# Local layers of a transformer block: another order of SyncE's transfers, and other orders and banks within a turn

## The diff under test

SyncE's turn now begins with `mix_v` of number s - 2 and `load_x`, then the store, and ends with the load of `resid` and the shift of `x_mid`, both of number s - 3; before it began with `mix_v` of s - 3 and had the shift ahead of the load of `resid`, and `load_x` last. Two waits of SyncE ahead of its first turn are gone. TensorE, VectorE, ScalarE and GpSimd get other orders within the turn, a number's parts may lie in the next turn, and banks 0 to 3 are given out in another way. No operation is added, taken away or changed in size.

```diff
--- before.py
+++ after.py
@@ -907,11 +907,11 @@
     out_stats, out_moments, out_done, stored = sem("out_stats"), sem("out_moments"), sem("out_done"), sem("stored")
     passed_sp, passed_dve, passed_pool = sem("passed_sp2"), sem("passed_dve2"), sem("passed_pool2")
 
-    X_AT, OUT_AT, H3_AT, DOWN_AT = 3, 2, 1, 2
-    QK_AT = ((1, 0, 1, 3), (3, 2, 3, 0))
-    TQ_AT, TK_AT, V_AT = (2, 2, 1, 2), (0, 0, 1, 3), (1, 2, 1, 0)
-    S_AT, PT_AT, W_AT = (4, 6, 4, 6), ((0, 3, 2, 2), (2, 0, 3, 1)), (3, 0, 3, 2)
-    GATE_AT, VALUE_AT = (1, 0, 3), (1, 2, 0)
+    X_AT, OUT_AT, H3_AT, DOWN_AT = 0, 3, 2, 0
+    QK_AT = ((1, 2, 0, 2), (0, 1, 0, 3))
+    TQ_AT, TK_AT, V_AT = (2, 3, 0, 1), (3, 2, 3, 0), (2, 1, 3, 2)
+    S_AT, PT_AT, W_AT = (4, 6, 4, 6), ((0, 1, 0, 2), (1, 3, 0, 3)), (2, 1, 0, 3)
+    GATE_AT, VALUE_AT = (1, 3, 1), (3, 2, 0)
@@ -970,27 +970,25 @@
             sp.dma_start(b2_l[:, :], b2[0].partition_broadcast(P)).then_inc(down_w, 16)
 
         def step(s, l):
-            mix_v(at(s, 3))
-            store_out(at(s, 7), layer_at(s, 7, l))
-            shift_mid(at(s, 4))
+            mix_v(at(s, 2))
+            load_x(at(s, 0))
+            store_out(at(s, 6), layer_at(s, 6, l))
             load_resid(at(s, 3), layer_at(s, 3, l))
-            load_x(at(s, 0))
+            shift_mid(at(s, 3))
 
         wait_apart(sp, y_taken, STEPS, passed_sp)
         load_small()
         load_attention()
-        wait_apart(sp, ln_done, 16 * NB, passed_sp)
-        wait_apart(sp, base_stored, 16 * NB, passed_sp)
         step(0, 0)
-        for s in range(1, 8):
+        for s in range(1, 7):
             step(s, 0)
-        with sp.Fori(8, NB) as s:
+        with sp.Fori(7, NB) as s:
             step(s, 0)
-        for s in range(NB, NB + 8):
+        for s in range(NB, NB + 7):
             step(s, 1)
-        with sp.Fori(NB + 8, LSTEPS) as s:
+        with sp.Fori(NB + 7, LSTEPS) as s:
             step(s, 1)
-        for s in range(LSTEPS, LSTEPS + 7):
+        for s in range(LSTEPS, LSTEPS + 6):
             step(s, 1)
         wait_apart(sp, stored, 16 * NB + 16, passed_sp)
 
@@ -1145,60 +1143,60 @@
-            turn_half(at(s, 2), 3, 1, ((at(s, 4), gelu_done, 3, 1), (at(s, 1), rope_done[0], 4, 3),))
-            turn_half(at(s, 2), 3, 0, ((at(s, 2), ptA_taken, 4, 3),))
-            weigh_v(at(s, 2), 2, ((at(s, 2), ptB_taken, 4, 3),))
-            weigh_v(at(s, 2), 3, ((at(s, 2), ptA_taken, 4, 4),))
-            project_v(at(s, 1), 0, ((at(s, 2), ptB_taken, 4, 4), (at(s, 1), rope_done[0], 4, 3),))
-            up_gate(at(s, 4), 1, ((at(s, 2), z_taken, 4, 2), (at(s, 5), gated_done, 3, 3),))
...
-            project_out(at(s, 2), layer_at(s, 2, l), 0, ((at(s, 0), rope_done[1], 4, 2), (at(s, 1), cq_taken, 4, 4), (at(s, 4), gated_done, 3, 2),))
-            project_out(at(s, 2), layer_at(s, 2, l), 1, ())
-            project_out(at(s, 2), layer_at(s, 2, l), 2, ())
-            project_qk(at(s, 0), 3, 1, ((at(s, 0), rope_done[0], 4, 2),))
-            project_qk(at(s, 0), 3, 0, ((at(s, 0), rope_done[1], 4, 3),))
-            project_out(at(s, 2), layer_at(s, 2, l), 3, ())
-            scores(at(s, 1), 2, ((at(s, 1), exp_done, 4, 1),))
-            turn_normed(at(s, 3), ((at(s, 0), rope_done[0], 4, 3), (at(s, 1), ck_taken, 4, 3), (at(s, 4), gated_done, 3, 1),))
-            turn_half(at(s, 1), 0, 0, ((at(s, 0), rope_done[1], 4, 4), (at(s, 4), gated_done, 3, 3),))
-            turn_half(at(s, 1), 0, 1, ((at(s, 2), mid_done, 1, 1), (at(s, 0), rope_done[1], 4, 2),))
-            scores(at(s, 1), 3, ((at(s, 1), exp_done, 4, 2),))
-            down(at(s, 4), layer_at(s, 4, l), 0, ((at(s, 1), ptB_taken, 4, 1), (at(s, 2), mid_done, 1, 1), (at(s, 4), gated_done, 3, 2),))
-            turn_half(at(s, 1), 1, 1, ((at(s, 1), ptA_taken, 4, 1),))
-            turn_half(at(s, 1), 1, 0, ((at(s, 0), rope_done[0], 4, 4), (at(s, 1), ck_taken, 4, 4),))
-            down(at(s, 4), layer_at(s, 4, l), 1, ())
-            down(at(s, 4), layer_at(s, 4, l), 2, ())
-            down(at(s, 4), layer_at(s, 4, l), 3, ())
-            weigh_v(at(s, 1), 0, ((at(s, 1), ptA_taken, 4, 2),))
-            up_gate(at(s, 3), 0, ((at(s, 3), h3_split, 1, 1),))
-            weigh_v(at(s, 1), 1, ((at(s, 1), ptB_taken, 4, 2),))
...
+            turn_k(at(s, 2), 2, ((at(s, 2), cq_taken, 4, 2),))
+            project_qk(at(s, 1), 1, 0, ((at(s, 2), ck_taken, 4, 2),))
+            turn_k(at(s, 2), 3, ((at(s, 2), cq_taken, 4, 3),))
+            turn_q(at(s, 2), 3, ((at(s, 1), rope_done[0], 4, 1), (at(s, 5), gelu_done, 3, 3),))
+            project_out(at(s, 3), layer_at(s, 3, l), 0, ((at(s, 2), ck_taken, 4, 3), (at(s, 5), gated_done, 3, 1),))
+            project_qk(at(s, 1), 2, 0, ((at(s, 2), ck_taken, 4, 4), (at(s, 1), rope_done[1], 4, 1),))
+            scores(at(s, 2), 0, ((at(s, 3), exp_done, 4, 3),))
+            project_qk(at(s, 1), 1, 1, ((at(s, 2), cq_taken, 4, 4), (at(s, 1), rope_done[0], 4, 1),))
+            project_qk(at(s, 1), 2, 1, ((at(s, 1), rope_done[0], 4, 3),))
+            project_qk(at(s, 1), 3, 0, ((at(s, 1), rope_done[0], 4, 2),))
+            scores(at(s, 2), 1, ((at(s, 3), exp_done, 4, 4),))
+            project_out(at(s, 3), layer_at(s, 3, l), 1, ())
+            project_out(at(s, 3), layer_at(s, 3, l), 2, ())
+            project_out(at(s, 3), layer_at(s, 3, l), 3, ())
+            scores(at(s, 2), 2, ((at(s, 2), exp_done, 4, 1),))
+            up_value(at(s, 5), 2, ((at(s, 1), rope_done[1], 4, 3), (at(s, 2), ck_taken, 4, 4), (at(s, 3), z_taken, 4, 3), (at(s, 6), x_written, 1, NB + 1),))
+            project_qk(at(s, 1), 3, 1, ((at(s, 3), mid_done, 1, 1), (at(s, 2), ck_taken, 4, 3),))
+            turn_normed(at(s, 4), ((at(s, 1), rope_done[0], 4, 4), (at(s, 2), ck_taken, 4, 2), (at(s, 5), gated_done, 3, 2),))
+            turn_half(at(s, 2), 0, 1, ((at(s, 1), rope_done[1], 4, 2), (at(s, 2), cq_taken, 4, 4),))
+            turn_half(at(s, 2), 0, 0, ((at(s, 5), gated_done, 3, 3), (at(s, 1), rope_done[1], 4, 3),))
+            scores(at(s, 2), 3, ((at(s, 2), exp_done, 4, 2),))
+            turn_half(at(s, 2), 1, 0, ((at(s, 2), ptB_taken, 4, 1),))
+            turn_half(at(s, 2), 1, 1, ((at(s, 1), rope_done[1], 4, 4), (at(s, 3), mid_done, 1, 1),))
+            down(at(s, 5), layer_at(s, 5, l), 0, ((at(s, 2), ptA_taken, 4, 1), (at(s, 5), gated_done, 3, 3),))
+            down(at(s, 5), layer_at(s, 5, l), 1, ())
+            down(at(s, 5), layer_at(s, 5, l), 2, ())
+            down(at(s, 5), layer_at(s, 5, l), 3, ())
+            up_gate(at(s, 4), 0, ((at(s, 2), ptA_taken, 4, 2), (at(s, 5), gelu_done, 3, 3),))
+            up_gate(at(s, 4), 1, ((at(s, 2), ptB_taken, 4, 2), (at(s, 3), mid_done, 1, 1), (at(s, 5), gated_done, 3, 1),))
+            turn_half(at(s, 2), 2, 1, ((at(s, 5), x_written, 1, NB + 1), (at(s, 2), ptA_taken, 4, 1),))
+            weigh_v(at(s, 2), 0, ((at(s, 4), h3_split, 1, 1), (at(s, 1), rope_done[0], 4, 4),))
+            weigh_v(at(s, 2), 1, ((at(s, 4), gelu_done, 3, 1), (at(s, 2), ptA_taken, 4, 2),))
+            turn_half(at(s, 2), 2, 0, ((at(s, 2), ptB_taken, 4, 3),))
+            turn_half(at(s, 2), 3, 1, ((at(s, 4), gelu_done, 3, 2), (at(s, 2), ptB_taken, 4, 2),))
+            turn_half(at(s, 2), 3, 0, ((at(s, 2), z_taken, 4, 1),))
+            weigh_v(at(s, 2), 2, ((at(s, 2), ptA_taken, 4, 3),))
+            weigh_v(at(s, 2), 3, ((at(s, 2), ptB_taken, 4, 4),))
+            turn_x(at(s, 0), ((at(s, 2), z_taken, 4, 3), (at(s, 1), rope_done[1], 4, 3),))
+            project_v(at(s, 1), 0, ((at(s, 2), ptA_taken, 4, 4), (at(s, 1), rope_done[0], 4, 4),))
+            project_v(at(s, 1), 1, ((at(s, 2), z_taken, 4, 2), (at(s, 1), rope_done[1], 4, 2),))
+            project_v(at(s, 1), 2, ((at(s, 2), z_taken, 4, 4), (at(s, 1), rope_done[1], 4, 4),))
...
+        run_local(pe, step, 5)
@@ -1322,41 +1320,41 @@
             last.then_inc(out_done, 1)
 
         def step(s, l):
+            take_cq(at(s, 2), 0)
+            square(at(s, 1), 0, 0)
+            take_cq(at(s, 2), 1)
+            take_cq(at(s, 2), 2)
+            take_cq(at(s, 2), 3)
+            square(at(s, 1), 1, 0)
+            square(at(s, 1), 2, 0)
+            norm_out(at(s, 6), layer_at(s, 6, l))
             square(at(s, 1), 1, 1)
-            square(at(s, 1), 2, 0)
             square(at(s, 1), 2, 1)
-            norm_out(at(s, 6), layer_at(s, 6, l))
             exponent(at(s, 2), 0)
+            square(at(s, 1), 3, 0)
+            exponent(at(s, 2), 1)
             square(at(s, 1), 3, 1)
-            exponent(at(s, 2), 1)
             take_high(at(s, 4))
-            square(at(s, 1), 3, 0)
             take_ptB(at(s, 2), 0)
             exponent(at(s, 2), 2)
+            take_ptB(at(s, 2), 1)
             exponent(at(s, 2), 3)
-            take_ptB(at(s, 2), 1)
-            take_z(at(s, 2), 0)
             gate(at(s, 4), layer_at(s, 4, l), 0)
             take_ptB(at(s, 2), 2)
+            gate(at(s, 4), layer_at(s, 4, l), 1)
+            take_z(at(s, 2), 0)
```

(91 more changed lines are left out.)

## The computation

```python
def _layer(x, wqkv, qs, ksc, wo, lg, lb, w1, b1, w2, b2):
    h = shift_token(x)                       # second half of the columns from the token before
    q, k, v = jnp.split(h @ wqkv, 3, axis=-1)       # 8 heads of 64
    q, k = rotary_xpos(l2norm(q) * qs, l2norm(k) * ksc)
    o = local_attention(q, k, v)             # windows of 64, each sees itself and the one before
    x = x + o @ wo
    h = shift_token(x)
    h = (h - h.mean(-1)) / jnp.sqrt(h.var(-1) + 1e-05) * lg + lb
    a, g = jnp.split(h @ w1 + b1, 2, axis=-1)
    return x + (a * gelu(g)) @ w2 + b2       # hidden width 341

for l in range(2):
    x = _layer(x, ...)
out = _layernorm(x0 + x)
```

## The kernel as it stood

| | before |
|---|---|
| time, median of 3 runs | 3375.34 us (3372.43 to 3377.64) |
| profiled execution, its time and its span | 3376.83 us, 3375.0 us |
| busy: PE, DVE, ACT, POOL | 93%, 69%, 68%, 53% |

### Profiler output for the unedited kernel

The page is one execution under the profiler, slowest core; times in us unless marked ns, Lnnn a source line. Parts: engine busy times, 40 slices in busy tenths (PEclk is TensorE's granted clock), DMA queues, the critical chain, the costliest instruction groups (busy, mean ns, idle before and its releaser), DMA issues.

```text
span 3375.0 us, 76018 instructions
## 1 busy us (share of the span) xinstructions
PE 3133.4 (93%) x25688; PEld 2188.5 (65%) x25752; DVE 2340.2 (69%) x4232; ACT 2285.3 (68%) x6196; POOL 1785.7 (53%) x2282
## 2 busy tenths in 40 slices
PE   7999999999999999999999689999999888888886
PEld 4666656656666666666666467777777666666675
DVE  5777767767777777777777567777777676566573
ACT  5666666666666666666666368777777676666674
POOL 2444444434434443444344577777777565566563
PEclk9999999999999999999999899999999999899998
DMA  4000000000000000000000111111111111111111
GB/s 115 5 11 10 1 11 11 4 9 10 11 3 11 11 11 1 11 11 4 4 8 10 44 35 37 35 34 36 35 41 27 42 44 28 44 46 29 42 44 40
DMA packets 95338, 81.54 MB, mean 24 GB/s; under 512 B 47538, under 2 KB 84412, under 8 KB 92988
## 3 DMA queue, kind: packets, MB, share of 16 engines
q1 hardware_dynamic: 95036, 77.80, 9.2%
HBM read 19.08 MB, written 8.39 MB: 8 GB/s over the span
## 4 chain that ended last, share of the span: by engine, by line
PE 69%; DVE 10%; DMA 7%; SPq 6%; issue 5%; POOL 1%; ACT 1%; DVEq 0%; POOLq 0%; ACTq 0%
PE bank L322 15%; PE bank L340 14%; PE bank L313 13%; PE bank L1001 8%; PE bank L262 8%; DMA late<-x_mid 6%; PE bank L350 3%; SPq L101 3%; PE bank L1093 2%; DVE rot_sin L1407 2%; DVE rot L1403 2%; PE bank L1037 1%; PE bank L1045 1%; DVE sumsq L1417 1%; SPq L91 1%
## 5 line engine op out<-in xcount | busy, mean ns | idle before, releaser
L658 POOL TENSOR_SCALAR probs<-probs,rec 128x512 f32<-128x512 f32 x1024 | 696.4, 694 | 971.1 <-DVE rec L449 952.7
L598 ACT ACTIVATE probs<-bank,negmax 128x512 f32<-128x512 f32 x1024 | 692.3, 684 | 320.6 <-DVE negmax L444 299.8
L444 DVE TENSOR_REDUCE negmax<-bank 128x2 f32<-128x1024 f32 x512 | 622.9, 1217 | 368.1 <-PE bank L313 368.1
L322 PEld LDWEIGHTS bank<-ident,probs 128*128 128x128 f32 x4096 | 453.3, 141 | 226.3 <-issue 168.4
L322 PE MATMUL bank<-ident,probs 128*128 128x128 f32 x4096 | 574.4, 278 | 12.0 <-issue 9.4
L340 PE MATMUL bank<-probsT,v 128*64 128x512 f32 x2048 | 497.7, 607 | 0.9 <-DVE late L474 0.9
L313 PE MATMUL bank<-kT,qT 64*128 64x512 f32 x3072 | 464.5, 419 | 1.8 <-DVE kT L439 1.4
L592 ACT ACTIVATE probsT<-bank 128x512 f32<-128x512 f32 x512 | 305.9, 597 | 225.9 <-PE bank L322 225.9
L313 PEld LDWEIGHTS bank<-kT,qT 64*128 64x128 f32 x3072 | 268.0, 186 | 228.6 <-issue 124.4
L1562 POOL TENSOR_TENSOR rot<-rot,rot_sin 128x1024 f32<-128x1024 f32 x128 | 303.8, 2374 | 175.8 <-DVE rot_sin L1407 172.1
L453 DVE COPY probsT<-bank 128x512 f32<-128x512 f32 x512 | 351.2, 686 | 39.2 <-PE bank L322 24.7
(11 more groups left out here) (120 smaller groups left out, 5285.0 us busy)
## 6 DMA issues: line engine op xcount, KB each, us to landing
v_mix<-v SPq DMA_DIRECT2D x32, 512.0 KB, 4.6
v_mix<-v SPq DMA_DIRECT2D x32, 384.0 KB, 6.0
x_slot<-in_L_attn_x SPq DMA_DIRECT2D x16, 256.0 KB, 2.9
work<-in_L_attn_x SPq DMA_DIRECT2D x8, 512.0 KB, 7.3
work<-late SPq DMA_DIRECT2D x16, 256.0 KB, 2.4
resid<-late SPq DMA_DIRECT2D x16, 256.0 KB, 2.1
x_slot<-work SPq DMA_DIRECT2D x32, 128.0 KB
late<-x_mid SPq DMA_DIRECT2D x32, 128.0 KB
```

The lines of the kernel that those rows point to most:

```text
L322: last = nc.tensor.transpose(bank[:, 4 + h, k * P:(k + 1) * P], probs[:, t, h, k * P:(k + 1) * P], ident[:, :])
L444: nc.vector.tensor_reduce(negmax[:, t, :], bank[:, 2 * (t % 2):2 * (t % 2) + 2, :], AX_X, ALU.max, negate=True).then_inc(max_ready, 1)
L598: last = nc.scalar.activation(probs[:, t, h, :], bank[:, 2 * (t % 2) + h, :], ACT.Exp, bias=negmax[:, t, h:h + 1], accum_out=sums[:, t, h: ...
L658: nc.gpsimd.tensor_scalar(probs[:, t, h, :], probs[:, t, h, :], rec[:, t, h:h + 1], 1.0, ALU.mult, ALU.mult).then_inc(normed, 1)
```

## Timing with the edit

Faster: a run takes 2.6% less time than it did.

| | after | before |
|---|---|---|
| time, median | 3285.90 us (3283.12 to 3287.41) | 3374.65 us (3372.43 to 3377.64) |
| ratio, 95% interval | 0.9736 (0.9719 to 0.9752) | 1 |
| profiled execution, its time | 3283.12 us | 3376.83 us |
| span of the profiled execution | 3281.3 us | 3375.0 us |

Both medians are of four executions; the three before of the table further up are among them. The spans lie 93.7 us apart and the medians 88.8, because the profiled execution of the kernel before is slower than its median and that of the kernel after is faster.

What follows compares the result with a forecast made beforehand. SyncE's queue was taken to bind the second local layer, while the first was already close to TensorE's work. 3375.3 - 133 (slow turns) - 6 (other orders) + 2 (drain) = 3238 us, 8 times in 10 between 3200 and 3290.

Steps and rivals of the forecast that it cites:

- The main cause of the gain: Second local layer: SyncE's queue binds, waiting for late `add_base`; TensorE's waits for `v_mix` and `probsT` should go.
- The slow turn: Second local layer: a turn of 50.45 us falls to 40.2, 10.3 us in 13 turns, 133 us.
- The step that failed: First layer: about 2 us more TensorE work before the last `weigh_v`; 0 to 0.5 us over 32 turns, some 6 us.
- way to the other side: All 32 turns: VectorE's and ScalarE's new banks and orders add 5 us waits, 160 us, about 3400 us; slower 0.05.
- The rival: In the `add_down` swap run: GpSimd's chain lengthens the turn; the swap shortens it by 0.6 us only, 3270 us or more.
- The drain: End of the kernel: the change gives a little back there, 2 us.

## Review

### Why the time fell by less than forecast

The change took 89 us off 3375 (3285.9 us against 3374.7). The forecast was 3238 us, with 3200 to 3290 as its range: the measured time lies in it, 4 us from its slow end.

**The main cause of the gain is that `v_mix` and the shift of `x_mid` no longer stand in SyncE's queue behind a late wait for `add_base`, and this was called rightly.** Before, a turn of the second local layer (the time from one number's `add_mid` to the next; a number is one sequence in one layer) lasted 47 to 51 us because SyncE waited for GpSimd's late `add_base` before it loaded `resid`, and `load_x`, `v_mix` and the output's store had to follow in the same queue before the shift of `x_mid` could go. GpSimd and SyncE's queue, in the kernel before:

```profile
2814.72 1.28 POOL L1651 TENSOR_TENSOR work<-x_mid,late 128x512 f32<-128x512 f32 x1
```

```profile
2782.97 1.07 SPq L93 DMA_DIRECT2D late<-x_mid  x1
2816.10 0.36 SPq L950 DMA_DIRECT2D late<-resid  x1
...
2818.59 6.48 SPq L101 DMA_DIRECT2D x_slot<-work  x1
```

The shift followed only at 2828.90, 8.2 us after the start of `add_mid` (2820.67). TensorE waited 5.1 us a turn for `v_mix` and up to 2.8 us for `probsT` behind the moments, and its granted clock fell to 0.92. With SyncE's new order alone, all other engines as before, the kernel took 3252.6 us (ratio 0.9647), and the second layer's turn fell to 40.0 us. With `add_base` alone moved ahead of the rotations, and SyncE untouched, it took 3263.3 us, with turns of 41.0 us. Either cut shortens the same round, from `add_mid` through SyncE's queue, the moments and TensorE to the next `add_mid`, so the two gains don't add. SyncE's order was worth 122 us in the kernel before, but only 34 us in the kernel after, which takes 3320.0 us with the old order put back: there `add_base` already runs ahead of the rotations. The edits of the other engines thus took 54 us off beside the old order and cost 33 us beside the new one.

By the Trainium skill's page "DMA: Bandwidth & Descriptors", section "Anatomy of one DMA — SWDGE (gpsimd) path", DMA engines do not wait on semaphores: the wait happens on the issuing sequencer before dispatch. The section describes GpSimd's transfers; the trace of the kernel before agrees for SyncE's. Between 2784.04, when the last transfer of the shift before was out, and 2816.10 us nothing left its queue, and the load of `resid` began 0.1 us after `add_base` ended (2816.00), with all that stood behind it still to come.

**The slow turn was sized too high.** The forecast took 50.45 us, the length of one turn, for all 13 slow turns and got 133 us. The 15 turns from number 14 to 29 took 722.1 us, which is 119.1 over 15 of 40.2 us: the first two were not slow and the next ones took 47 to 49 us. That is 14 us of the miss. The count of 13 was right, but the slow turns took 49.4 us in the mean.

**The step that failed is the other engines' orders.** The forecast said that more TensorE work between `project_out` and the last `weigh_v` would make the round through the shift fit better, and took 6 us off for it (the middle of its 0 to 0.5 us a turn over 32 turns would be 8). The first layer's 13 turns lost 10.3 us instead (41.0 us a turn against 40.2), and the second layer's turn stayed 1 us above the first's old 40.2, 12.9 us over 15 turns. The reason is the place of `add_down` in VectorE's list and the bank that it holds. In the kernel after:

```profile
2841.88 0.68 DVE L1457 TENSOR_TENSOR x_mid<-bank,work 128x512 f32<-128x512 f32 x1
...
2851.66 0.87 DVE L1467 BATCH_NORM_STATS2 stats<-late 128x6 f32<-128x128 f32 x4 [1.42 <-DMA late<-x_mid]
2852.68 0.38 DVE L1471 BATCH_NORM_AGGREGATE mv<-stats 128x2 f32<-128x6 f32 x4 [0.15 <-DVE stats L1467]
2853.15 0.69 DVE L1495 TENSOR_TENSOR work<-bank,work 128x512 f32 x1
...
2883.09 0.68 DVE L1457 TENSOR_TENSOR x_mid<-bank,work 128x512 f32<-128x512 f32 x1
```

```profile
2853.90 0.66 PE L1075 MATMUL bank<-ident,probs 128*128 128x128 f32 x4 [1.66 <-DVE work L1495]
```

`add_down` (L1495) reads bank 0. It is now listed behind `mid_moments`, whose first instruction waits 1.42 us for the shift, and TensorE's next write to bank 0, `turn_half`, comes right then and waits 1.66 us. (In the kernel before, too, a `turn_half` waits for the bank of `add_down`, but there `add_down` is listed ahead of the moments.) From there TensorE's list, almost without a gap, leads to the next `project_out` and `add_mid`: 12.0 us from `add_mid` to `turn_half` and 29.2 to the next `add_mid`, together the turn of 41.2. The forecast looked at what waits for the shift by name (`mid_moments` and VectorE's copies to `probsT`) and not at what merely stands behind it in VectorE's list and holds a bank. It had named new waits from VectorE's order as its way to the other side, at 5 us a turn; they came, at 1.5 to 1.9 us.

The Trainium skill states on its page "TensorE: Matmul & The Clock Gate", in the section "Architectural detail: the array is 16× 32×32, not 1× 128×128", that VectorE's queue is strict first in, first out. The trace agrees: TensorE's `down`, whose result `add_down` reads, ended by 2850.84, and `add_down` started only at 2853.15, behind the moments at 2852.68.

One swap shows it. With `add_down` put ahead of `mid_moments` and nothing else changed, `add_down` started 9.2 us after `add_mid` in place of 11.45, the moments as early as before (10.0 us), TensorE's wait was gone, and the first layer's turn fell from 41.0 to 39.9 us; the kernel took 3260.7 us, 25 less than the change as made (ratio 0.9671 against 0.9736, intervals apart). The rival was GpSimd's chain of reciprocal roots, held up by `reciprocal` and `sum_squares` behind the moments. With these two moved up, 1.7 and 3.9 us earlier after `add_mid`, and `add_down` left behind, the kernel took 3321.7 us: no turn was shorter, and `add_down` came 0.8 us later still. So of the 33 us that the other engines' edits cost beside SyncE's new order, the place of `add_down` accounts for 25. The 8 us that are left, against SyncE's order alone, are in the traces 4.5 us in 15 turns of the second layer (40.5 us a turn against 40.0), 3.7 in the drain (107.7 us against 104.0) and 3.2 in the start, less 3.6 in the first layer and the turn behind it. TensorE waits in the second layer up to 0.8 us a turn for GpSimd's `rot`, but no run isolates that.

The forecast's gain in the first layer did exist, hidden under this wait: with VectorE's whole tail as before, the kernel took 3258.8 us, and the first layer's 13 turns took 514.1 us (39.7 us a turn) against 521.7 before (40.2). Which of the remaining edits gives these 0.5 us a turn is not shown.

**The drain** was given 2 us and cost 5.3; the start gave back 3.1. The terms of the miss in the traces are 14 for the slow turns, 12.9 for the second layer, 16.3 for the first (from -6 to +10.3), 3.3 for the drain and -3.1 for the start, together 43 us: 137 were forecast, and the span of the profiled executions fell by 93.7.

### What to carry to other kernels

When one engine's list is a queue of transfers, add up what stands between its last wait and the transfer that the critical round needs; move that work ahead of the wait, or the producer of the wait forward. And before crediting a new order with slack, list for each instruction that waits on something late what is listed behind it on the same engine, and which buffers those later instructions hold: here an addition of 0.7 us, put behind the wait for a transfer, cost 25 us.

### What the runs showed of the hardware

The third `x_slot` transfer carries 0.8 KB, yet its row in SyncE's queue lasts as a rule 6.3 to 6.6 us in SyncE's old order and 7.2 to 7.7 us in the new one, where `v_mix` goes just ahead (single ones reach 9.0). The third transfer of `x_mid`, as small, mostly takes 1.0 to 1.3 us (2.9 at most). Why was not tried. Nothing urgent follows the `x_slot` transfer in the new order.

The granted clock was lower where TensorE waited longer: 1.00 in the 41.2 us turns with a wait of 1.7 us, 0.92 before, with 5.1 and 2.8 us of waits in a turn. In between, the same wait gave both. With `sum_squares` 3 and `reciprocal` 3 moved up in the kernel after, TensorE waited 2.6 us for `add_down` in every turn, and every other turn had the lower clock. Two such turns, and then two stretches of the second one, shortly after its wait ended at 2365.57 (busy time of PE, PEld, DVE, ACT, POOL, then granted clock):

```profile
2310.80:2352.60 41.80, 38.93 (x451) 31.17 (x450) 30.95 (x60) 31.77 (x100) 29.95 (x29) 1.00 0.15 34
2352.60:2395.90 43.30, 40.46 (x453) 32.76 (x450) 30.98 (x60) 32.01 (x100) 29.96 (x29) 0.96 0.15 33
2367.50:2368.50 1.00, 1.00 (x24) 1.00 (x24) 0.00 (x0) 0.80 (x2) 0.56 (x3) 0.50 0.00 0
2368.50:2369.50 1.00, 1.00 (x17) 0.88 (x14) 0.00 (x0) 1.00 (x3) 0.64 (x3) 0.50 0.00 0
```

The clock stood at 0.50, the lower level of 1.2 GHz, in these two microseconds, and was back at 1.00, the level of 2.4 GHz, from 2370.50 on. TensorE idled as long in the one turn as in the other (2.9 and 2.8 us), so the 1.5 us of the longer turn are all busy time at the lower clock. Here a wait of TensorE cost more than its own length in every second turn.
